# Attention with a fused mask, norm factor and row maximum on VectorE, head outputs split over ScalarE and GpSimd, and a reordered top-2 prologue

**Profiler page.** The page is one execution under the profiler, slowest core; times in us unless marked ns, Lnnn a source line. Parts: engine busy times, 40 slices in busy tenths (PEclk is TensorE's granted clock), DMA queues, the critical chain, the costliest instruction groups (busy, mean ns, idle before and its releaser), DMA issues. The chain is left out here.

```text
span 891.9 us, 15859 instructions
## 1 busy us (share of the span) xinstructions
PE 812.1 (91%) x5183; PEld 701.1 (79%) x5183; DVE 714.3 (80%) x1456; ACT 499.6 (56%) x1079; POOL 350.8 (39%) x404
## 2 busy tenths in 40 slices
PE   4898999999667999999999999999975899999995
PEld 3676788888555888888888888887753799999995
DVE  5775798887896898889888998898776488888882
ACT  2112433223136786778776777777623387777772
POOL 2101122122345665466554565554010344455423
PEclk9998999999889999999999999999985699999998
DMA  6001011110100010001000100000024678799832
GB/s 225 1 0 36 19 53 37 52 53 18 47 1 1 25 48 1 1 16 34 25 1 1 41 3 1 1 1 1 1 70 168 205 231 225 176 263 232 218 61 25
DMA packets 24248, 58.37 MB, mean 65 GB/s; under 512 B 5160, under 2 KB 11696, under 8 KB 23664
## 3 DMA queue, kind: packets, MB, share of 16 engines
q1 hardware_dynamic: 18128, 48.56, 17.0%
q0 software_dynamic: 5760, 7.87, 5.6%
q10 hardware_dynamic: 288, 1.05, 0.4%
HBM read 51.43 MB, written 6.03 MB: 64 GB/s over the span
## 5 line engine op out<-in xcount | busy, mean ns | idle before, releaser
L1042 ACT ACTIVATE PT_hi<-bank 128x384 fp32r<-128x384 f32 (+1 forms) x128 | 69.8, 545 | 85.2 <-PE bank L1147 85.1
L1034 ACT ACTIVATE probs<-bank,exp_bias,r 128x384 f32<-128x384 f32 (+1 forms) x128 | 92.9, 726 | 4.2
L1298 DVE TENSOR_REDUCE negmax<-bank 128x1 f32<-128x384 f32 (+1 forms) x128 | 78.8, 616 | 10.6 <-PE bank L1138 10.4
L1581 POOL DMA_INDIRECT out_x<-d_y_rows,d_scatter_index x30 | 50.8, 1693 | 90.8 <-DVE d_y_rows L1796 86.2
L1305 DVE TENSOR_TENSOR PT_lo<-bank,PT_hi 128x384 fp32r<-128x384 f32 (+1 forms) x128 | 78.9, 616 | 9.3 <-ACT PT_hi L1042 9.3
L1777 DVE TENSOR_TENSOR d_w_lo<-d_w_raw,d_w_hi 128x1024 fp32r<-128x1024 f32 x60 | 73.4, 1225 | 7.3 <-ACT d_w_hi L1610 6.7
L957 POOL TENSOR_TENSOR r<-means,c_minus_half 128x6 f32<-128x6 f32 x32 | 46.0, 1436 | 69.2 <-DVE means L1262 69.2
L88 PE MATMUL bank<-d_hT_of_slot_hi,d_w_lo 128*128 128x256 f32 x240 | 69.4, 289 | 2.7 <-DVE d_hT_of_slot_lo L1787 2.7
L948 POOL TENSOR_TENSOR squares<-q_rows 128x512 f32<-128x512 f32 x32 | 33.3, 1042 | 97.4 <-ACT kv_rows L999 96.5
L1147 PE MATMUL bank<-ident,probs 128*128 128x128 f32 x448 | 70.3, 274 | 0.8 <-DVE PT_lo L1305 0.8
L89 PE MATMUL bank<-d_hT_of_slot_lo,d_w_hi 128*128 128x256 f32 x240 | 68.3, 284 | 0.0
(11 more groups left out here) (269 smaller groups left out, 2800.4 us busy)
## 6 DMA issues: line engine op xcount, KB each, us to landing
d_w_raw<-in_wd SPq DMA_DIRECT2D x60, 512.0 KB, 5.1
b_w_raw<-in_wb SPq DMA_DIRECT2D x17, 384.0 KB, 3.1
c_w_raw<-in_wqkv SPq DMA_DIRECT2D x4, 1024.0 KB, 4.9
c_wo_raw<-in_wo SPq DMA_DIRECT2D x4, 512.0 KB, 3.7
ctxT_raw<-in_ctxT ACTq DMA_DIRECT2D x2, 512.0 KB, 6.9
x<-in_x SPq DMA_DIRECT2D x2, 512.0 KB, 7.2
h_rows<-h SPq DMA_DIRECT2D x2, 512.0 KB, 5.6
out_x<-x SPq DMA_DIRECT2D x1, 1024.0 KB, 8.3
```

The lines of the kernel that those rows point to most:

```text
L1034: act.activation(probs[:, slot, 0:keys], banks[slot][:, 0:keys], ACT.Exp, bias=bias[:, slot:slot + 1], scale=r[:, b % 4, n % 2, n // 2:n / ...
L1042: act.activation(PT[0][:, n // 4, 0:kt, n // 2 % 2, j * P:j * P + P], banks[2 + j][:, 0:kt * P].rearrange("p (k n) -> p k n", k=kt), ACT.C ...
L1298: v.tensor_reduce(negmax[:, slot:slot + 1], banks[slot][:, 0:keys], AX_X, ALU.max, negate=True).then_inc(s["negmax_done"], 1)
L1581: p.indirect_dma_start(out=out, in_=y[:, i % 2, t, :], in_offset=None, compute_op=ALU.add, out_offset=bass.IndirectOffsetOnAxis(ap=scatter ...
```

**Starting point.**

| Quantity | Before |
|---|---|
| Time, median of 3 (lowest to highest) | 892.27 us (891.49 to 893.49) |
| Profiled execution, its own time; its span | 893.72 us; 891.9 us |
| Busy over the span: TensorE, VectorE, ScalarE, GpSimd | 91%, 80%, 56%, 39% |
| Busy in 390 to 450 us: TensorE, VectorE, ScalarE, GpSimd | 59.05, 54.27, 45.17, 35.78 us |
| One attention group, from its transposes at 427.77 to those eight groups on at 598.65, divided by 8 | 21.36 us |
| TensorE waiting for the exponential (L1034) ahead of score products, 300 to 650 us | 7.0 us in 29 waits |
| TensorE granted clock, 390 to 450 us; 660 to 700 us | 1.00; 0.51 and 0.50 of full speed |

**Reference program.**

```python
q = rms_norm(q, q_norm_w); k = rms_norm(k, k_norm_w)
k_ctx = rms_norm(k_ctx, k_norm_w)
q = q * cos + rotate_half(q) * sin
k = k * cos + rotate_half(k) * sin
k_full = jnp.concatenate([k_ctx, k], axis=1)
...
causal = jnp.where(j > i, -jnp.inf, 0.0)
scores = jnp.einsum('blhd,bmhd->bhlm', q, k_full) * scale + mask
probs = jax.nn.softmax(scores, axis=-1)
out = jnp.einsum('bhlm,bmhd->blhd', probs, v_full)
return out @ wo
...
weights, selected = jax.lax.top_k(gate_probs, K)
weights = weights / jnp.sum(weights, axis=-1, keepdims=True)
comb = jnp.zeros((n, E)).at[jnp.arange(n)[:, None], selected].set(weights)
h = jax.nn.gelu(jnp.einsum('nd,edf->enf', x, w1) + b1[:, None, :])
expert_out = jnp.einsum('enf,efd->end', h, w2) + b2[:, None, :]
out = jnp.einsum('ne,end->nd', comb, expert_out)
```

**Patch.**

- The mask product on TensorE goes. The mask is a table of +2^100 above the diagonal, and the query tables carry a minus sign. One VectorE operation per unit reads the score bank, adds the mask, multiplies by the norm factor, writes the negated scores to SBUF and their row minimum to a column. The exponential reads these with scale -1. A score bank is free for the next unit once that operation is done.
- A head's output is scaled by two ScalarE copies into a buffer of two heads, and one GpSimd addition per head adds it to x. That buffer holds the rotary tables before. GpSimd's part of the next norm moves into its steps.
- In the top-2 prologue the combine weights, their transposes and the first quarter of the b2 products come before the placement, the split of the weights after it.

```diff
-MASKED = -float(2 ** 100)
+MASKED = float(2 ** 100)
...
+        self.part = sb("tables_then_out_of_head", [P, 2, 2 * D], F32)
+        self.cos = self.part[:, 0, 0:2 * HD].rearrange("p (j d) -> p j d", j=2)
+        self.sin = self.part[:, 0, 2 * HD:].rearrange("p (j d) -> p j d", j=2)
+        self.headnorm = [self.part[:, 1, 0:HD], sb("headnorm_k", [P, HD], F32)[:]]
...
+        self.above = sb("above", [P, KEYS], F32)
...
-    def split_hi(self, act, ident):
-        act.wait_ge(self.tables_loaded, 64)
-        act.activation(self.above16[:], self.above[:], ACT.Copy).then_inc(self.constants_ready, 1)
-        act.activation(self.ident16[:], ident[:], ACT.Copy).then_inc(self.constants_ready, 1)
+    def split_hi(self, act):
...
+            def add_out(g, b, h):
+                p.wait_ge(s["out_scaled"], (g * REP + h + 1) * 2)
+                at_least(p, s["out_added"], g * REP + h)
+                at = slice(2 * (b % B), 2 * (b % B) + 2)
+                p.tensor_tensor(x[:, at, :], x[:, at, :], part[:, h % 2].rearrange("p (j d) -> p j d", j=2),
+                                ALU.add).then_inc(s["out_added"], 1)
+
             def step(g, b, n, kv):
+                if n == 1 and lies(g - 2):
+                    add_out(g - 2, b - 2, 3)
+                if n == 5 and lies(g - 1):
+                    add_out(g - 1, b - 1, 0)
+                if n == 6 and lies(g - 1):
+                    add_out(g - 1, b - 1, 1)
                 if n in (3, 7) and lies(g + 2):
                     squares(g + 2, n // 4)
                     rope(p, g + 2, n // 4)
                     inverse_root(g + 2, b + 2, n // 4)
+                if n == 7 and lies(g - 1):
+                    add_out(g - 1, b - 1, 2)
+                if is_step(g, n, 6):
+                    next_norm.gpsimd(p, 0)
+                    next_start.split(p)
+                if is_step(g, n, 12):
+                    next_norm.gpsimd_of_pair(p, 0)
             heads(step)
-            next_norm.gpsimd(p, 0)
-            next_start.split(p)
-            next_norm.gpsimd_of_pair(p, 0)
...
-                if n == 0:
-                    act.wait_ge(s["r_ready"], g * 2 + 2)
-                act.wait_ge(s["negmax_done"], u + 1)
-                act.activation(bias[:, slot:slot + 1], negmax[:, slot:slot + 1], ACT.Copy,
-                               scale=r[:, b % 4, n % 2, n // 2:n // 2 + 1]).then_inc(s["bias_ready"], 1)
-                act.wait_ge(s["bias_ready"], u + 1)
+                act.wait_ge(s["highest_done"], u + 1)
                 at_least(act, s["p_turned"], u - 1)
                 at_least(act, s["rtotal_done"], g - 1)
-                act.activation(probs[:, slot, 0:keys], banks[slot][:, 0:keys], ACT.Exp,
-                               bias=bias[:, slot:slot + 1], scale=r[:, b % 4, n % 2, n // 2:n // 2 + 1],
+                act.activation(probs[:, slot, 0:keys], minus_scores[:, slot, 0:keys], ACT.Exp,
+                               bias=minus_highest[:, slot:slot + 1], scale=-1.0,
                                accum_out=total[:, g % 2, n:n + 1]).then_inc(s["exp_done"], 1)
...
+            def scale_out(g, h):
+                act.wait_ge(s["out_done"], g * REP + h + 1)
+                act.wait_ge(s["rtotal_done"], g + 1)
+                at_least(act, s["out_added"], g * REP + h - 1)
+                for j in range(2):
+                    n = 2 * h + j
+                    act.activation(part[:, h % 2, j * D:j * D + D], banks[7][:, j * D:j * D + D], ACT.Copy,
+                                   scale=rtotal[:, g % 2, n:n + 1]).then_inc(s["out_scaled"], 1)
...
+                if n == 1 and lies(g - 2):
+                    scale_out(g - 2, 3)
+                if n in (3, 5, 7) and lies(g - 1):
+                    scale_out(g - 1, (n - 3) // 2)
...
-                at_least(pe, s["exp_done"], u - 1)
+                at_least(pe, s["highest_done"], u - 1)
                 out = banks[j]
                 product(pe, out[:, 0:keys], both(qT, ALL, b % 2, h, slice(j * P, j * P + P)),
-                        both(kT, ALL, b % 2, slice(0, keys)), True, False, shared=True)
-                pe.matmul(out[:, keys - P:keys], ident16[:], above16[:], start=False, stop=True,
-                          skip_group_check=True).then_inc(s["scores_ready"], 1)
+                        both(kT, ALL, b % 2, slice(0, keys))).then_inc(s["scores_ready"], 1)
...
-                at_least(pe, s["out_added"], (g * REP + h) * 2)
+                at_least(pe, s["out_scaled"], (g * REP + h) * 2)
...
             def row_max(g, b, n):
 
                 u, slot, keys = g * UNITS + n, n % 2, keys_of(n % 2)
+                if n == 0:
+                    v.wait_ge(s["r_ready"], g * 2 + 2)
                 v.wait_ge(s["scores_ready"], u + 1)
-                at_least(v, s["bias_ready"], u - 1)
-                v.tensor_reduce(negmax[:, slot:slot + 1], banks[slot][:, 0:keys], AX_X, ALU.max,
-                                negate=True).then_inc(s["negmax_done"], 1)
+                at_least(v, s["exp_done"], u - 1)
+                v.tensor_tensor_reduce(minus_scores[:, slot, 0:keys], banks[slot][:, 0:keys],
+                                       weights.above[:, KEYS - keys:], r[:, b % 4, n % 2, n // 2:n // 2 + 1],
+                                       MASKED, ALU.add, ALU.min,
+                                       minus_highest[:, slot:slot + 1]).then_inc(s["highest_done"], 1)
...
-            def add_out(g, b, h):
-
-                v.wait_ge(s["out_done"], g * REP + h + 1)
-                v.wait_ge(s["rtotal_done"], g + 1)
-                at_least(v, s["out_added"], (g * REP + h) * 2)
-                for j in range(2):
-                    t, n = 2 * (b % B) + j, 2 * h + j
-                    v.scalar_tensor_tensor(x[:, t, :], banks[7][:, j * D:j * D + D], rtotal[:, g % 2, n:n + 1],
-                                           x[:, t, :], ALU.mult, ALU.add).then_inc(s["out_added"], 1)
...
-            for m, scale in ((0, SCALE), (1, 1.0)):
-
-                wide = headnorm[:, m:m + 1, :].to_broadcast([P, 2, HD])
-                own.tick(v.scalar_tensor_tensor(cosw[m][:], cos[:], scale, wide, ALU.mult, ALU.mult))
+            for m, scale in ((0, -SCALE), (1, 1.0)):
...
-            ranks row_tokens combineT row_weights b2_of_tiles0 b2_of_tiles2 b2_of_tiles4 b2_of_tiles6""".split())}
+            ranks combineT b2_of_tiles0 row_tokens row_weights b2_of_tiles2 b2_of_tiles4 b2_of_tiles6""".split())}
...
-            split_w(0)
-            split_w(1)
             act.wait_ge(s["route_matmuls"], routed["combineT"])
             for half in range(2):
                 act.activation(logitsT[:, half], banks[6 + half][0:ED, :], ACT.Copy).then_inc(s["combineT_copied"], 1)
-            split_w(2)
-            split_w(3)
+            for q in range(4):
+                split_w(q)
...
+            def sum_b2(i):
+                for t in (2 * i, 2 * i + 1):
+                    pe.wait_ge(s["combineT_copied"], t // HT + 1)
+                    ins = pe.matmul(banks[2 + i][:, t % 2 * D:t % 2 * D + D],
+                                    logitsT[:, t // HT, t % HT * P:t % HT * P + P], start.b2[:],
+                                    start=t % 2 == 0, stop=t % 2 == 1, skip_group_check=True)
+                ins.then_inc(s["route_matmuls"], 1)
...
+            pe.wait_ge(s["combine_ready"], 1)
+            for t in range(TILES):
+                ins = pe.transpose(banks[6 + t // HT][0:ED, t % HT * P:t % HT * P + P], combine[:, t, :], ident[:])
+            ins.then_inc(s["route_matmuls"], 1)
+            sum_b2(0)
...
-            pe.wait_ge(s["combine_ready"], 1)
-            for t in range(TILES):
-                ins = pe.transpose(banks[6 + t // HT][0:ED, t % HT * P:t % HT * P + P], combine[:, t, :], ident[:])
...
+            for i in range(1, 4):
+                sum_b2(i)
...
             choose(0)
             choose(1)
             weights()
+            combined()
             places()
-            combined()
+            place_weights()
             row_tokens()
-            place_weights()
+            add_b2(0)
             w_lo(0)
             w_lo(1)
             row_weights()
-            for i in range(4):
+            for i in range(1, 4):
```

More of the change, by code:

```diff
@@ L619, in _ @@
             unit(1, 1, True)
-            attention_weights.split_hi(act, ident)
+            attention_weights.split_hi(act)
             with act.Fori(0, PAIRS) as i:
@@ L781, with __init__ @@
 class AttentionWeights:
-    def __init__(self, sb, sb_till_split, sem, dram):
+    def __init__(self, sb, sem, dram):
         self.raw = sb("c_w_raw", [P, WQ + 2 * WK], F32)
@@ L797, in __init__ @@
         self.w_hi, self.w_lo = sem("c_w_hi"), sem("c_w_lo")
-        self.constants_ready = sem("c_constants_ready")
         self.parts = [slice(part * WQ, part * WQ + WQ) for part in range(2)]
@@ L801, in __init__ @@
                       (self.raw_o[:], dram["wo"][0], self.wo_loaded),
```

(61 more changed lines are left out.)

**Effect.** Run time went up by 1.4%.

The kernel became slower: 904.51 us, median of 4 runs (904.21 to 905.66), against 891.88 us for the kernel before beside it; ratio 1.0141, 95% interval 1.0123 to 1.0159. The profiled spans are 902.4 and 891.9 us, 10.5 us apart.

What follows compares the result with a forecast made beforehand. TensorE was taken to set the pace, busy 59.05 of 60 us, so only work leaving its queue counts. 892.3 us less 15 (mask and bank wait) less 2.8 (prologue) plus 1 (last addition) gave about 875 us, range 866 to 887.

Steps and rivals of the forecast that it cites:

- All fit, but tighter.: In the groups: the work added to VectorE, ScalarE and GpSimd fits, so two thirds of 22 us, 15, are counted.
- GpSimd's four additions a group: On GpSimd in the groups: about 4 us of a 21.36 us group, where it is idle for some 8.
- ScalarE swaps a bias for a scaled copy.: On ScalarE in the groups: a scaled copy replaces a bias; no cost of its own was put in the sum.
- The mask and the bank's wait: On TensorE: 128 mask products, about 15 us, and most of 7.0 us waiting for score banks; 15 of 22 counted.
- The prologue of the top-2 stage: Transposes and a quarter of the products leave the chain, 3.5 us, less some 0.7 for the weighting: 2.8 us gained.
- The last output addition: At the end of attention: it takes two engines instead of one and gives about 1 us back.
- The forecast rival: Fused operation takes twice 0.68 us; VectorE limits at 22.8 us a group, time about 913 us; chance of slower 0.10.
- The 21.36 us for a group: The length of a group before the change, against which GpSimd's additions and the rival's 22.8 us were set.

**Why the prediction was wrong.**

It said 875 us (866 to 887), faster with 0.85; it was 904.51 us, slower. The gains that it counted came; two costs that it took for covered outweighed them.

**The main cause** is where the output additions went. With them put back on VectorE, and the fused operation and the new prologue kept, the kernel took 867.5 us, 2.8% less than before. The 37 us from there to 904.5 fall into three parts, to about 2 us each: about 15 us are a collision of GpSimd's additions with VectorE's rotary operations (the same additions at another place of GpSimd's order, less the last one, took 887.8 us, and a step of the tail with one takes 1.9); some 12 us are those additions' length and what they still collide with, most of it in the tail of attention, from its last reduction of squared rows to the gate of the next stage (cut to one column: 878.0 us); and for the last 10 us ScalarE's scaled copies are left. As copies into an unused buffer, in the same places beside VectorE's additions, they cost 16.7 us; that the 10 us are these less the additions that VectorE no longer does is a reading, no run shows it.

**The step that failed first: "All fit, but tighter."** It set GpSimd's four additions a group, about 4 us, against GpSimd's idle time. The idle time was there: moved ahead of the inverse root, the additions added nothing to a group without a change of weights that additions of one column didn't (24.13 us both). But behind the root they start at the moment when the root releases VectorE's rotary sum, and there the two engines hold each other up: the sum takes 1387 instead of 814 ns, the context key's norm 1377 instead of 345, and two additions 3.12 us that took 2.73 ahead of the root. An addition took 1.45 us on average, 5.8 us a group. The key's norm factor, 706 instead of 287 ns on average, then meets GpSimd's next squaring in every second half group. VectorE lost 4.0 us a group so and had been freed of 8 additions of 0.48 us, 3.8 us. The Trainium skill has the rule, in "SBUF — State Buffer", section "Who interferes with whom": a VectorE instruction with two SBUF inputs contends with a GpSimd instruction that reads SBUF, and VectorE instructions with at most one SBUF input outside the two-port modes do not. The trace agrees: the rotary sum reads two SBUF tensors and went to 1387 ns, while the fused operation for 384 keys, which reads the scores from a bank and one SBUF tensor, took 0.62 us beside an addition (at 438.47, the additions from 438.01 to 441.12) and 0.61 us on average. The rule would have told to look at what VectorE does behind the root.

**The second: "ScalarE swaps a bias for a scaled copy."** By length it is nearly a fair swap (0.58 us for the biases of two units, against 0.84 us for the two copies of a head). By place it isn't: the copies stand ahead of an exponential and of the attention output's high part, whose bank TensorE waits for. Copies into an unused buffer cost 16.7 us there, and 3.7 one step later, behind that high part.

**The terms that held.** The mask and the bank's wait were put at 22 us, and two thirds of it, 15, counted. With the additions back on VectorE the last reduction of attention came 21.5 us earlier than before (595.33 against 616.81), a group took 22.66 us instead of 24.36, so no third had to be taken off. The prologue of the top-2 stage was put at 2.8 us and gave 4.7, of which 3.6 lie behind the logits, where its order was changed.

**A term that was too small.** The last output addition was to give 1 us back; the tail got 5.1 us longer. Of these, 2.7 are lost up to the last exponential (31.5 us behind the last reduction before, 34.2 after): three additions behind the last root take 4.50 us and meet the rotary sum once more. The other 2.4 lie between the last exponential and the gate, which takes 16.75 us before, 19.14 after, and 15.55 with additions of one column that still pass through both engines. So it is the additions' length, not the way over two engines.

**The forecast rival** was a fused operation of twice 0.68 us. It took 0.74 us and 0.08 us to hand out the minimum, and VectorE bears it: with the additions back on it too, it is busy 56.9 of 60 us in the kernel of 867.5 us. With the fused operation undone and the additions left on GpSimd the kernel took 934.2 us. The way to the other side was real, but in a part of the change that the prediction had passed as free.

**A misread number.** The 21.36 us for a group divided the time of seven groups by eight: two reductions of squared rows come in each group, and those of before at 360.39 and 384.75, two halves apart, make it 24.36. The terms of the sum were counted by products and didn't rest on it; the rival's 913 us did.

**What to carry to other kernels.**

Work moved to an engine with idle time is priced by its place in that engine's order and by what runs beside it, not by busy shares: ask which instruction it delays, and which instruction of another engine starts by the same release. In an engine that works in order, put work that can wait behind what the limiting engine waits for; here one step made 13 us. And when a change has several parts, price each part's rival: the part that looks free needs one too.

**What the runs showed of the hardware.**

- GpSimd's additions and VectorE's operations with two SBUF tensors nearly took turns: from 425.24 to 428.50 us, in 3.26 us, they did two additions (2.73 us where they stood ahead of the root) and two VectorE operations (0.82 and 0.35 us without additions beside them), 3.90 us of work. It hit short operations worst, 345 ns becoming 1377.
- VectorE operations with one SBUF tensor and a scalar were delayed too: the means from 0.17 to 0.75 us on average where the additions were moved beside them, and the key's norm factor from 0.29 to 1.10 us where it started 0.03 us behind GpSimd's squaring (441.30, 441.27). The same page of the Trainium skill, "SBUF — State Buffer", in the same section lists `tensor_scalar` among those that can contend, in the two-port modes; the trace shows the delay, not the mode.
- Not delayed beside GpSimd's additions, where these were moved ahead of the root: the low part of the probabilities, with one operand in a bank, at 0.68 us, and the reduction of the squared rows, with one SBUF input, at 0.94.
- The wait of VectorE's fused operation for the inverse root (16.2 us on the page) is one of the inferred releasers: at 438.47 us the operation starts, the root ended at 438.03, and the score product that it also needs started at 438.00 and lasted 0.34 us, so it ended later. The root that this unit needs was done at 425.27.
